# A macaron block on one core: the half-sequence count packed into the tile's row word, and the first list's pads sent with every second tile

## The chip, the cores and the metric

The kernel runs on one core of a Trainium2 chip. The core has five engines that run their own instruction streams and meet only through semaphores: TensorE (PE), VectorE (DVE), ScalarE (ACT), GpSimd (POOL) and SyncE (SP). SP computes nothing; in this kernel it issues most of the transfers, and every one of its instructions, register work too, runs one after another. The metric is the time of one execution in microseconds; lower is better. It is given as the median of several runs, and one further execution was taken with the profiler.

## The reference

The input is 4 sequences of 1024 tokens with 128 channels. Three residual steps follow each other: a mixture-of-experts feed-forward step, a linear recurrence over the tokens, and the same feed-forward step again.

```python
x = x + 0.5 * ffn(layernorm(x))          # 8 experts, each token goes to its best 2
x = x + lru(layernorm(x))                # complex diagonal recurrence over 1024 tokens
x = x + 0.5 * ffn(layernorm(x))          # same weights as the first

# ffn: logits = x @ router_w.T + router_b; top-2 experts, softmax over the two
# one expert: h = x @ w1[e].T + b1[e]; h1, h2 = split(h); (silu(h1) * h2) @ w2[e].T + b2[e]
```

Only the two chosen experts of each token enter the result, so 8192 token-expert pairs are computed in each feed-forward step, out of 32768.

## The kernel before

Each feed-forward step f (0 or 1) sorts its pairs by expert. GpSimd writes each token's row, with its destination and weight, to the region of its expert in a table in HBM (`rows_dram`, 128 rows for each of its indirect transfers). A region holds rows of one expert, in the order in which tokens come. A tile is 256 rows of one region; there are 39 tiles in each step, and tiles are taken in the order in which the rows they need are ready. Rows become ready by half sequences (8 of them): a tile's entry in the tile list tells its expert, its first row, and how many half sequences must have landed.

VectorE computes that list as one number for each tile, packed as half count, row and expert, and takes it apart (`tile_list`, lines 966 to 982) into `tex_i` (expert), `half_i` (half sequences) and `toff_i` (row). The first step has one list for all 39 tiles. The second has two: one for tiles 0 to 16 from three sequences, and one for tiles 17 to 38, which is made while the first is worked on. This document calls the 39 tiles of the first step the first list, and tiles 0 to 16 of the second step the second list.

For each tile, SP's `load` (lines 428 to 457) reads the row and the half count into registers, waits until that many halves have landed (`s_rows`, raised by GpSimd at line 516), waits until TensorE has finished the tile four before (`s_up`, since `xt_t` has four buffers), issues the transposing transfer that brings the 256 rows into `xt_t` (line 440), and the small one that brings destinations and weights into `meta` (line 444). A value read into a register is one load from memory, one register computation and one check of its bounds.

Behind the last row of each region, up to 255 rows of a tile would hold old data. So SP also writes one block of empty rows (a pad) at the end of each of the 8 regions, where the count is known, and one behind all regions (`pad`, `pad_end`, lines 419 to 426). Pads go out between loads: in the first step with tiles 4 to 11, one with each tile; in the second with tiles 9 to 16, after a wait for the final counts (`s_ends`, line 447). Tile 21 is the first that can be cut short, and its load waits until all nine pads have landed (line 436).

TensorE works on a tile in four quarters: 6 matmuls of a quarter of the first layer (lines 1509 to 1511, `up`) and, beside it, 6 of the second layer of the tile two before (lines 1531 to 1533, `down`). The result of `up` goes to a ring of six PSUM banks (four banks in the second list), where ScalarE takes the gate (line 680) and VectorE the product (line 1259); a bank can be used again when VectorE's product of its last user is done. ScalarE scales the result of `down` by the weights into `yout` (line 698, eight buffers), and GpSimd scatters it to HBM with two indirect transfers for each tile (line 546). GpSimd works in one order: 42 row transfers first, then in the first step for each tile the two of `yout` and two more of rows, until all rows are sent; after tile 11 it reports the last half sequence as landed. A tile's result can only go into its `yout` buffer when the tile eight before has been sent.

VectorE also works through other tasks between the products of a tile: in the first step the tables of the recurrence, in the second the routing of the last sequence, which ends in the counts that the pads wait for and in the list for tiles 17 to 38.

Of the kernel before, what the change touches and what calls it, by code (L numbers as in the profile page):

```python
# [8 lines left out]
I32 = mybir.dt.int32  # L9
ACT = mybir.ActivationFunctionType  # L10
ALU = mybir.AluOpType
# [6 lines left out]
NE, HID, TOPK = 8, 512, 2  # L18
HB = HID // P
SLOT = 256  # L20
NTILE = TOPK * TOK // SLOT + NE - 1
REG = TOK + SLOT
# [11 lines left out]
STEP = 4  # L34
# [8 lines left out]
HALVES = 2 * BATCH  # L43
# [6 lines left out]
AT_HALF = 1 << 19  # L50
NOWHERE = HALVES * AT_HALF + NE * NE * REG + NE - 1
ALL_SENT = (TOPK * GT * (BATCH - 2) - AHEAD_2 - 1) // 2
LATE_SENT = max(BURSTS)
HALF = SEQ // 2
CHUNK = 4
NC = SEQ // CHUNK
# [4 lines left out]
def macaron_block(nc, x, nu_log, theta_log, b_re, b_im, c_re_t, c_im_t, d_vec, gamma_log,  # L61
                  router_t, router_b, w1_t, b1_t, w2_t, b2, out):
    ctx = ExitStack()
    with ctx:
        def sb(name, shape, dt=FP32):
            return ctx.enter_context(nc.sbuf_tensor(name, shape, dt))
# [83 lines left out]
        unused = sb("unused", [P, 4])  # L150
        toff_i = sb("toff_i", [SEGS, 2, NTILE], I32)
        tex_i = sb("tex_i", [SEGS, 2, NTILE], I32)
        half_i = sb("half_i", [1, 2, NTILE], I32)
        pad_i = sb("pad_i", [P, 2, NE], I32)
        needed_i = sb("needed_i", [P, LATE, NE], I32)
        needed = sb("needed", [P, LATE, NE])
# [223 lines left out]
        def _(sp):  # L380
# [32 lines left out]
            for f in range(2):  # L413
# [5 lines left out]
                def pad(e):  # L419
                    row0 = sp.value_load(pad_i[0:1, f, e:e + 1], min_val=0, max_val=NE * REG - SLOT)  # L420
                    sp.dma_start(rows_dram[f][bass.ds(row0, SLOT), :].rearrange("(p r) w -> p r w", r=2),
                                 padrow[:, :, :]).then_inc(s_pad, 16)
# [5 lines left out]
                def load(t, n, dma):  # L428
                    if f > 0 and t == KNOWN:

                        sp.wait_ge(s_tab, 3)
                    row0 = sp.value_load(toff_i[0:1, f, t:t + 1], min_val=0, max_val=NE * REG)  # L432
                    halves = sp.value_load(half_i[0:1, f, t:t + 1], min_val=1, max_val=HALVES)  # L433
                    sp.wait_ge(s_rows[f], halves)
                    if t == FIRST_OF[HALVES - 1]:

                        sp.wait_ge(s_pad, 16 * (NE + 1) * (f + 1))

                    wait(sp, s_up[HB - 1], n(1 - STEP))
                    sp.dma_start_transpose(xt_t[:, t % STEP, :, :], halves_dram[f][bass.ds(row0, SLOT), 0:2 * P])\  # L440
                        .then_inc(s_xt[t % STEP], 16)

                    wait(sp, s_ysent[t % OUTS], 32 * sent_before(f, t + OUTS - METAS, OUTS))
                    sp.dma_start(meta[:, t % METAS, :, :],  # L444
                                 rows_dram[f][bass.ds(row0, SLOT), P:].rearrange("(r p) w -> p r w", p=P))\
                        .then_inc(s_meta[t % STEP], 16)
                    if f > 0 and t == KNOWN - NE:

                        sp.wait_ge(s_ends, 1)
                    first_pad = STEP if f == 0 else KNOWN - NE  # L450
                    if first_pad <= t < first_pad + NE:
                        pad(t - first_pad)
                    if t == STEP:
                        pad_end()
                    if f > 0 and t == RANKED + 2:
                        second_row(1, LATE)
# [296 lines left out]
        def _(dve):  # L753
# [213 lines left out]
            def tile_list(n, f):  # L967
# [2 lines left out]
                dve.wait_ge(s_listed, n + 1)  # L970
                yield from linked(V.tensor_copy(entry_i[:, lo:hi], list_row(n)[:, lo:hi]))
                ins = V.tensor_scalar(tex_i[:, f, lo:hi], entry_i[:, lo:hi], NE - 1, None, ALU.bitwise_and)
                V.tensor_scalar(half_i[:, f, lo:hi], entry_i[0:1, lo:hi], AT_HALF.bit_length() - 1, None,
                                ALU.logical_shift_right)
                V.tensor_scalar(toff_i[:, f, lo:hi], entry_i[:, lo:hi], NE.bit_length() - 1,
                                AT_HALF // NE - 1, ALU.logical_shift_right, ALU.bitwise_and).then_inc(s_tab, 1)
                yield from linked(ins)
                yield from linked(V.tensor_scalar(of_expert[:, lo:hi], tex_i[:, f, lo:hi], expert_at[:, :], None,
                                                  ALU.is_equal))
# [653 lines left out]
```

## Time and profile before

| what | value |
|---|---|
| median of 3 runs | 509.63 us (508.66 to 513.56) |
| the profiled execution | 510.1 us |
| its span, first to last instruction | 508.4 us |
| TensorE busy | 443.3 us, 87% of the span |
| VectorE busy | 427.9 us, 84% |
| ScalarE busy | 344.2 us, 68% |
| GpSimd busy | 304.4 us, 60% |

The span lies 1.7 us below the profiled execution's own time; the rest lies around the program. A tile stage takes most of each feed-forward step: the first tile's products start at 57.5 us in the first step and at 317.9 us in the second, and the stages end near 222 us and 489 us. Between them lie the recurrence and the second routing. Register work, waits and the issue of transfers are not counted as busy in the table; on SP they are nearly all there is, so SP is read from the chain of waits and from the order of time of its issues (the engine is called SPq there).

### The profile page before, as it was taken

What the parts mean: (1) busy time and instruction counts of PE and PEld (TensorE: products, weight loads), DVE (VectorE), ACT (ScalarE), POOL (GpSimd) and SP (SyncE); (2) the same over time, 40 slices, a digit from 0 to 9 for tenths busy, and PEclk for the clock granted to TensorE, in tenths of its full rate; (3) what the DMA queues carried; (4) which work ended last, traced back from release to release, by engine and by line L of the source; (5) the groups of instructions that cost most, each with busy time, mean ns of one, the idle gap of its engine ahead of it and who ended that gap; (6) DMA issues with size and microseconds to landing.
All of it is one profiled execution on the core that took longest, in us unless ns stands there. A gap on an engine that the chain in (4) does not pass through costs nothing.

```text
span 508.4 us, 15697 instructions
## 1 busy us (share of the span) xinstructions
PE 443.3 (87%) x4586; PEld 393.6 (77%) x4586; DVE 427.9 (84%) x1406; ACT 344.2 (68%) x786; POOL 304.4 (60%) x307
## 2 busy tenths in 40 slices
PE   6782599999999999999889893999999999999940
PEld 2772389879999999975888892798888899999940
DVE  8988999889999997769999898589987777777773
ACT  4896179778888888865143641877678888888830
POOL 1077778877777777560001777777677775444470
PEclk9555699999999999999999996799999999999985
DMA  7971444344324433153001223453344343333176
GB/s 259 386 214 52 116 107 101 98 100 90 88 72 93 93 67 67 44 193 146 1 0 54 90 63 91 98 123 72 86 109 107 90 96 81 54 57 64 38 249 248
DMA packets 91662, 54.12 MB, mean 106 GB/s; under 512 B 70924, under 2 KB 81950, under 8 KB 91584
## 3 DMA queue, kind: packets, MB, share of 16 engines
q1 hardware_dynamic: 82496, 36.18, 27.9%
q0 software_dynamic: 9088, 16.94, 11.3%
q8 instruction: 44, 0.72, 0.6%
q14 instruction: 34, 0.28, 0.2%
HBM read 17.25 MB, written 23.24 MB: 80 GB/s over the span
## 4 chain that ended last, share of the span: by engine, by line
PE 52%; DVE 18%; SPq 14%; issue 6%; DMA 6%; ACT 3%; POOL 0%; DVEq 0%; POOLq 0%; ACTq 0%
PE bank L1509 10%; PE bank L1511 9%; PE bank L1510 9%; SPq L440 5%; PE bank L1531 5%; PE bank L1532 5%; PE bank L1533 4%; PE bank L1365 2%; DMA xt_t<-rows 2%; PE bank L1484 2%; SPq L432 2%; SPq L433 2%; PE bank L1480 2%; DVE xres L1143 2%; SPq L444 2%
## 5 line engine op out<-in xcount | busy, mean ns | idle before, releaser
L546 POOL DMA_INDIRECT y<-yout,meta x156 | 164.7, 1056 | 79.7 <-ACT yout L698 37.9
L529 POOL DMA_INDIRECT rows<-rows,slot_i x128 | 137.6, 1075 | 110.9 <-DVE slot_i L930 72.3
L1259 DVE SCALAR_TENSOR_TENSOR wst<-bank,bias,wst 128x256 f32<-128x256 f32 x312 | 149.3, 481 | 45.9 <-ACT wst L680 43.8
L1509 PE MATMUL bank<-xt_t,w1h 128*128 128x256 f16 x624 | 172.1, 276 | 13.1 <-DMA xt_t<-rows 11.5
L680 ACT ACTIVATE wst<-bank,bias 128x256 f32<-128x256 f32 x312 | 145.8, 473 | 52.1 <-PE bank L1511 45.2
L1511 PE MATMUL bank<-xt_t,w1l 128*128 128x256 f16 x624 | 172.0, 276 | 0.0
L1510 PE MATMUL bank<-xt_t,w1h 128*128 128x256 f16 x624 | 172.0, 276 | 0.0
L1531 PE MATMUL bank<-w2h,wst 128*128 x624 | 121.3, 219 | 0.2
L1533 PE MATMUL bank<-w2h,wst 128*128 x624 | 120.0, 219 | 0.0
L1532 PE MATMUL bank<-w2l,wst 128*128 x624 | 120.0, 219 | 0.0
L1265 DVE TENSOR_TENSOR wst<-wst 128x512 f16<-128x512 f32 x156 | 107.8, 691 | 3.7 <-ACT wst L688 3.6
L688 ACT CAST wst<-wst 128x512 f16<-128x512 f32 x156 | 95.3, 611 | 17.0 <-DVE wst L1259 15.3
L1509 PEld LDWEIGHTS bank<-xt_t,w1h 128*128 x624 | 61.7, 99 | 21.2 <-issue 16.3
L1511 PEld LDWEIGHTS bank<-xt_t,w1l 128*128 x624 | 61.7, 99 | 7.9
L1531 PEld LDWEIGHTS bank<-w2h,wst 128*128 128x128 f16 x624 | 60.9, 98 | 6.5 <-issue 2.8
L1510 PEld LDWEIGHTS bank<-xt_t,w1h 128*128 x624 | 61.8, 99 | 4.2
L594 ACT ACTIVATE xn<-xres,shift,rstd 128x128 f32<-128x128 f32 x96 | 38.2, 481 | 38.5 <-DVE shift L854 38.5
L1532 PEld LDWEIGHTS bank<-w2l,wst 128*128 128x128 f16 x624 | 60.9, 98 | 3.1
L1533 PEld LDWEIGHTS bank<-w2h,wst 128*128 128x128 f16 x624 | 61.0, 98 | 0.0
L698 ACT ACTIVATE yout<-bank,meta 128x128 f32<-128x128 f32 x156 | 48.6, 363 | 2.5 <-PE bank L1533 2.3
L1365 PEld LDWEIGHTS bank<-rwt,xnt 128*128 128x128 f32 x128 | 21.7, 263 | 2.2 <-issue 2.1
L1365 PE MATMUL bank<-rwt,xnt 128*128 128x8 f32 x128 | 21.8, 308 | 1.3 <-ACT xnt L608 1.3
(235 smaller groups left out, 483.2 us busy)
## 6 DMA issues: line engine op xcount, KB each, us to landing
rows<-rows SPq DMA_DIRECT2D x16, 256.0 KB, 3.3
yin<-y SPq DMA_DIRECT2D x8, 512.0 KB, 5.7
wst<-in_w_t SPq DMA_DIRECT2D x6, 512.0 KB, 8.3
y<-yout,meta POOLq DMA_INDIRECT x156, 3.0
rows<-padrow SPq DMA_DIRECT2D x18, 130.0 KB
xres<-in_x SPq DMA_DIRECT2D x8, 256.0 KB, 5.1
yin<-in_w_t SPq DMA_DIRECT2D x4, 512.0 KB, 7.1
rows<-rows,slot_i POOLq DMA_INDIRECT x128, 2.3
```

What stands on the lines that cost most here:

```text
L529: pool.indirect_dma_start(out=rows_dram[f], out_offset=bass.IndirectOffsetOnAxis(ap=slot_i[:, k, f, g, t:t + 1], axis=0), in_=rows[:, k, g ...
L546: pool.indirect_dma_start(out=y_dram[f], out_offset=bass.IndirectOffsetOnAxis(ap=meta_i[:, t % METAS, r, 0:1], axis=0), in_=yout[:, t % OU ...
L680: nc.scalar.activation(gate[:, j, :], up_bank(f, t, j)[:, 0:SLOT], ACT.Silu, scale=1.0 / WS, bias=bias[:, j, t:t + 1]).then_inc(s_gate[j], 1)
L688: nc.scalar.copy(acth[:, t % BUFS, 2 * half:2 * half + 2, :], act[:, 2 * half:2 * half + 2, :]).then_inc(s_acth[half], 1)
L1259: V.scalar_tensor_tensor(act[:, j, :], up_bank(f, t, j)[:, SLOT:], bias[:, HB + j, t:t + 1], gate[:, j, :], ALU.add, ALU.mult).then_inc(s_ ...
L1265: V.tensor_tensor(actl[:, t % BUFS, h2, :], act[:, h2, :], acth[:, t % BUFS, h2, :], ALU.subtract).then_inc(s_actl[half], 1)
L1509: T.matmul(o, w1h[:, bass.ds(at, P)], xt_t[:, t % STEP, 0, :], start=True, stop=False)
L1510: T.matmul(o, w1h[:, bass.ds(at, P)], xt_t[:, t % STEP, 1, :], start=False, stop=False)
L1511: ins = T.matmul(o, w1l[:, bass.ds(at, P)], xt_t[:, t % STEP, 0, :], start=False, stop=True)
L1531: T.matmul(o, acth[:, t % BUFS, c, rs], w2h[:, bass.ds(at, P)], start=False, stop=False)
L1532: T.matmul(o, acth[:, t % BUFS, c, rs], w2l[:, bass.ds(at, P)], start=False, stop=False)
L1533: ins = T.matmul(o, actl[:, t % BUFS, c, rs], w2h[:, bass.ds(at, P)], start=False, stop=(c == HB - 1 and r == 1))
```

## The change

The half count and the row of a tile are no longer taken apart by VectorE. It writes both as one word into `toff_i`, by one shift, and `half_i` goes. SP reads that word once, masks the row out of it, checks the row's bound, shifts the half count out of it, and waits for it as before. The first step's pads go out with tiles 5, 7, ... 19 in place of 4, 5, ... 11. The one block behind all regions stays with tile 4. The second step's pads stay where they are.

```diff
+ROWS_UP = AT_HALF // NE
...
-        half_i = sb("half_i", [1, 2, NTILE], I32)
...
-                    row0 = sp.value_load(toff_i[0:1, f, t:t + 1], min_val=0, max_val=NE * REG)
-                    halves = sp.value_load(half_i[0:1, f, t:t + 1], min_val=1, max_val=HALVES)
-                    sp.wait_ge(s_rows[f], halves)
+                    found = sp.value_load(toff_i[0:1, f, t:t + 1], min_val=ROWS_UP, max_val=HALVES * ROWS_UP + NE * REG)
+                    row0 = sp.snap(nc.s_assert_within(found & (ROWS_UP - 1), 0, NE * REG))
+                    sp.wait_ge(s_rows[f], sp.snap(found >> (ROWS_UP.bit_length() - 1), min_val=1, max_val=HALVES))
...
-                    first_pad = STEP if f == 0 else KNOWN - NE
-                    if first_pad <= t < first_pad + NE:
-                        pad(t - first_pad)
+                    first_pad, apart_by = (STEP + 1, 2) if f == 0 else (KNOWN - NE, 1)
+                    if t in range(first_pad, first_pad + apart_by * NE, apart_by):
+                        pad((t - first_pad) // apart_by)
...
-                V.tensor_scalar(half_i[:, f, lo:hi], entry_i[0:1, lo:hi], AT_HALF.bit_length() - 1, None,
-                                ALU.logical_shift_right)
-                V.tensor_scalar(toff_i[:, f, lo:hi], entry_i[:, lo:hi], NE.bit_length() - 1,
-                                AT_HALF // NE - 1, ALU.logical_shift_right, ALU.bitwise_and).then_inc(s_tab, 1)
+                V.tensor_scalar(toff_i[:, f, lo:hi], entry_i[:, lo:hi], NE.bit_length() - 1, None,
+                                ALU.logical_shift_right).then_inc(s_tab, 1)
```

On SP, the load of the first list's tile 0 (the other 77 loads change in the same way; `ISA` is a register computation or a check, `REGISTER_ALU` one register operation):

```order
 L432 TENSOR_LOAD toff_i [waits s_tab]
 L432 ISA x2
-L433 TENSOR_LOAD half_i
-L433 ISA x2
+L433 REGISTER_ALU x2
+L433 ISA
+L434 REGISTER_ALU
 L440 ISA [waits s_rows0]
 L440 DMA_TRANSPOSE xt_t<-rows 128x2x256
```

One load from memory, one computation and one check make room for three register operations and one check.

On SP, what stands between the two transfers of the first list's tile 4 and the transposing one of tile 5, before:

```order
L444 DMA meta<-rows 128x2x2
L420 TENSOR_LOAD pad_i
L420 ISA x2
L421 ISA
L421 DMA rows<-padrow 128x260
L425 DMA rows<-padrow 128x260
L432 TENSOR_LOAD toff_i
L432 ISA x2
L433 TENSOR_LOAD half_i
L433 ISA x2
L440 ISA [waits s_up3,s_rows0]
L440 DMA_TRANSPOSE xt_t<-rows 128x2x256
```

and of the change:

```order
L444 DMA meta<-rows 128x2x2
L425 DMA rows<-padrow 128x260
L432 TENSOR_LOAD toff_i
L432 ISA x2
L433 REGISTER_ALU x2
L433 ISA
L434 REGISTER_ALU
L440 ISA [waits s_up3,s_rows0]
L440 DMA_TRANSPOSE xt_t<-rows 128x2x256
```

The first region's pad, with its own load from memory, has moved behind tile 5; from there on it is pad, no pad, pad, up to tile 19. The other engines keep their order, but that VectorE has one small instruction fewer in each of its three lists.

## Rows read from the trace of the kernel before

**Rows 1.** The page: the chain that ended last, by engine.

```profile
PE 52%; DVE 18%; SPq 14%; issue 6%; DMA 6%; ACT 3%; POOL 0%; DVEq 0%; POOLq 0%; ACTq 0%
```

**Rows 2.** TensorE in order of time: start, duration, instruction [idle before, released by].

```profile
73.89 0.27 PE L1509 MATMUL bank<-xt_t,w1h 128*128 128x256 f16 x1
...
109.39 0.28 PE L1509 MATMUL bank<-xt_t,w1h 128*128 128x256 f16 x1 [1.04 <-DMA xt_t<-rows]
...
215.33 0.27 PE L1509 MATMUL bank<-xt_t,w1h 128*128 128x256 f16 x1
...
359.04 0.27 PE L1509 MATMUL bank<-xt_t,w1h 128*128 128x256 f16 x1
...
373.53 0.28 PE L1509 MATMUL bank<-xt_t,w1h 128*128 128x256 f16 x1 [0.82 <-DMA xt_t<-rows]
...
404.32 0.27 PE L1509 MATMUL bank<-xt_t,w1h 128*128 128x256 f16 x1
```

**Rows 3.** SP's issues in order of time: start, duration, transfer.

```profile
72.36 1.23 SPq L440 DMA_TRANSPOSE xt_t<-rows  x1
...
105.67 1.23 SPq L440 DMA_TRANSPOSE xt_t<-rows  x1
...
108.85 1.34 SPq L440 DMA_TRANSPOSE xt_t<-rows  x1
...
147.62 1.21 SPq L440 DMA_TRANSPOSE xt_t<-rows  x1
...
360.43 1.23 SPq L440 DMA_TRANSPOSE xt_t<-rows  x1
...
388.19 1.22 SPq L440 DMA_TRANSPOSE xt_t<-rows  x1
```

**Rows 4.** The chain of waits around the load of tile 8: start, duration, what.

```profile
86.19 0.27 SPq L433
...
86.48 0.15 SPq L433
...
86.69 0.02 SPq L433
...
86.80 0.04 SPq L440
...
88.79 0.28 SPq L420
...
89.91 0.27 SPq L432
```

**Rows 5.** SP's waits, 130 to 150 us: in total, times, longest.

```profile
SPq L440 <- POOLq L516: 5.1, 1, 5.1
```

**Rows 6.** GpSimd's row transfers, 78 to 96 us and 96 to 148 us: busy, mean ns.

```profile
L529 POOL DMA_INDIRECT rows<-rows,slot_i x6 | 8.7, 1453 | 1.8 <-issue 1.8
...
L529 POOL DMA_INDIRECT rows<-rows,slot_i x19 | 19.5, 1024 | 5.8 <-issue 3.7 <-DMA y<-yout,meta 1.5 <-PE bank L1511 0.6
```

**Rows 7.** Three stretches: busy PE, PEld, DVE, ACT, POOL; clock; DMA share; GB/s.

```profile
78.00:96.00 18.00, 17.19 (x207) 15.76 (x204) 17.10 (x50) 15.09 (x39) 14.66 (x10) 1.00 0.41 98
96.00:148.00 52.00, 50.85 (x604) 46.09 (x603) 46.44 (x139) 42.16 (x98) 40.42 (x39) 1.00 0.40 89
...
360.00:370.00 10.00, 9.69 (x111) 8.14 (x109) 9.58 (x34) 6.33 (x17) 7.28 (x7) 1.00 0.38 96
```

**Rows 8.** VectorE, GpSimd and ScalarE in order of time, single rows.

```profile
58.56 5.21 DVE L996 SCALAR_TENSOR_TENSOR w2l<-yin,w2h 128x1024 f16<-128x1024 f32 x4
...
147.91 0.99 POOL L546 DMA_INDIRECT y<-yout,meta  x1 [0.30 <-issue]
...
150.57 0.37 ACT L698 ACTIVATE yout<-bank,meta 128x128 f32<-128x128 f32 x1
...
319.10 3.19 ACT L594 ACTIVATE xn<-xres,shift,rstd 128x128 f32<-128x128 f32 x8 [4.70 <-DVE shift L854]
...
367.52 0.48 DVE L1259 SCALAR_TENSOR_TENSOR wst<-bank,bias,wst 128x256 f32<-128x256 f32 x1
```

## The prediction

> **What bounds the kernel now.** I read the chain of waits first. It gives 52% of the span to TensorE, 18% to VectorE and 14% to SP's queue [rows 1]. SP computes nothing, so the question is where its 14% lie. The chain in order of time puts them into two stretches: the first list's loads up to tile 12, and the second list's loads from tile 10, both of them the stretches in which pads go out.
>
> Then TensorE in order of time. The reader should look at the starts of tiles. Rows 2 hold, in this order, the first product of tiles 4, 12 and 38 of the first list and of tiles 9, 12 and 19 of the second step. From tile 12 to tile 38 of the first list pass 105.94 us, 4.075 for each of 26 tiles: that is TensorE when it is fed. From tile 4 to tile 38 pass 141.44 us where 34 fed tiles take 138.55: 2.9 us are lost, and the wait of 1.04 us for `xt_t` ahead of tile 12 is one piece of it [rows 2]. In the second step tiles 9 to 19 take 45.28 us where ten fed tiles take 40.75: 4.5 us more, the 0.82 us ahead of tile 12 among them. A part of these 4.5 us is work for the second list of tiles (lines 1394 and 1407), which stays.
>
> Then SP's issues. Rows 3 hold the transposing transfers of tiles 5, 12, 13 and 23 of the first list and of tiles 10 and 16 of the second. With a pad behind each, seven loads take 33.31 us, 4.76 each; in the second list six take 27.76 us, 4.63 each; the load of tile 13, with no pad ahead of it, comes after 3.18 us [rows 3]. A fed tile takes 4.075. So SP is too slow for TensorE while each load carries a pad, and fast enough without. It starts with tiles in hand (`xt_t` has four buffers), and that is why TensorE begins to wait only late in the stretch.
>
> **The price of one load.** Reading the half count is a load from memory at 86.19, a computation at 86.48 and a check at 86.69 that ends at 86.71 [rows 4]; the next instruction could follow at about 86.76, so 0.57 us go. Three register operations and a check come. No row of this queue shows such an operation alone. The nearest cheap one is the address computation of 0.04 us at 86.80, the nearest dear one the computation of 0.15 us at 86.48, and a pause of 0.03 to 0.05 us stands between any two. Cheap, the four cost 3 x 0.08 + 0.06 = 0.30 us; dear, 3 x 0.20 + 0.07 = 0.67 us. The saving is 0.27 us for each load, or at the other end a loss of 0.10. I take the cheap end: a mask and a shift are one operation each, as the address is, while the computation of 0.15 us tests two bounds.
>
> **First list.** A pad costs SP 1.12 us, from 88.79 to the next load at 89.91 [rows 4]. Two loads with one pad then take 2 x (3.18 - 0.27) + 1.12 = 6.94 us, where TensorE takes 8.15. At the dear end they take 7.68. SP stays ahead at both ends, so all of the 2.9 us lost between tiles 4 and 38 can come back. The pads themselves, and the wait for them ahead of tile 21, cost nothing: the last one now goes out two loads ahead of that wait, and TensorE by then has three tiles in hand.
>
> What is late next is GpSimd. Tile 23 is the first that needs all half sequences, and its load stood 5.1 us in front of GpSimd's report [rows 5]; it went out at 147.62 [rows 3]. GpSimd does not wait for TensorE there: it has rows left to send until then, back to back with pauses of 0.3 us [rows 6], so the report comes when it did. From that issue to the first product I allow the 3.72 us that tile 12 needed (105.67 to 109.39, rows 2 and 3), which gives 151.3. Tile 23 began at 109.39 + 11 x 4.075 = 154.2 and would now begin at 151.3. The gain of 2.9 us just fits, with nothing to spare by this row.
>
> One more wait appears. ScalarE scales tile 19 at 150.57, into the buffer of tile 11, whose second transfer GpSimd began at 147.91 for 0.99 us [rows 8]. Moved 2.9 us ahead, ScalarE comes at 147.7 and waits 1.2 us and the landing. Behind it in its order stand the gates of the next tile, and VectorE's products wait for those. I price it at nothing, since TensorE has six banks, 6.1 us of quarter tiles, before it meets one that is not yet free; if that cover were gone it would cost those 1.2 to 2 us.
>
> The start of the list gains nothing: tile 0 comes a load's saving earlier, but VectorE is at the second layer's weights until 58.56 + 5.21 = 63.77 [rows 8], and TensorE stops for its first products in tile 1 either way. At most 0.3 us.
>
> **Second list.** Here each load keeps its pad. From the load of tile 10 on, SP is late, and the step falls from 4.63 to 4.36 us, still over 4.075. So SP's savings come out at TensorE one for one: eight loads, tiles 10 to 17, 8 x 0.27 = 2.2 us of the 4.5. Tile 11 alone cannot take its part at once: its first quarter needs the bank of tile 10, whose product ends at 367.52 + 0.48 = 368.00 [rows 8], and VectorE is busy for 9.58 of the 10 us there [rows 7]. The waits behind it (0.82 us ahead of tile 12, rows 2) leave room to make that up. At the dear end, 8 x 0.10 = 0.8 us are lost; nothing else in the list moves.
>
> The start of this list: the first load is on the path, but ScalarE normalises the last sequence from 319.10 to 322.29 before its first gate [rows 8], with a VectorE result before that, and neither moves. I count 0.2 us, between 0 and 0.6. One VectorE instruction fewer per list I count at nothing: there the chain goes on through the row word, which still has to be made.
>
> **Sum.** 2.9 + 2.2 + 0.2 = 5.3 us. The profiled execution took 510.1 us, so 504.8; the median of the runs lies 0.5 below it, so **504.3 us**, 1.0% under 509.63. What a measurement tells from no change here is about 1%, or 504.5: the forecast sits at that border.
>
> **A rule against it.** GpSimd's row transfers took 1453 ns in the mean from 78 to 96 us and 1024 ns from 96 to 148 us [rows 6]; VectorE was busy for 95% of the first stretch and 89% of the second [rows 7]. If VectorE, better fed, fills 96 to 110 us as it did the time before, some eight transfers take 0.43 us more: 3.4 us, and the first list gains nothing. The Trainium skill ("SBUF — State Buffer", section "SBUF: two separate sides") says that a VectorE instruction in a two-port mode locks GpSimd out while it writes descriptors. By that rule the total would be the 507.2 of the first rival; the two rows agree with it in sign, and no row here shows which VectorE instruction held the port. I stay with 1024 ns, because from tile 12 on, at 109 us, TensorE was fed without a break, VectorE had its full work with it, and 39 of the 52 us behind the mean of 1024 ns are of that kind.
>
> **The rivals.**
> - GpSimd binds. Its report slips by about 3 us, tile 23 starts where it did, and only the second list gains: 509.6 - 2.4 = 507.2. For it: a fit with nothing to spare, and rows 6 and 7. Against it: the fed stretch inside the same mean. Chance 0.20.
> - The register operations are dear. Then only the spread pads gain, 2.9 less the 0.8 of the second list: 507.5. For it: no row shows the operation. Chance 0.08.
> - Slower. Pads now go out with tiles up to 19, until about 73.89 + 12 x 4.075 = 123 us (tile 16 starts, a buffer of `xt_t` is free for tile 19), where the last stood ahead of tile 12's load at 105.67; and GpSimd's transfers beside pads stay at 1453 ns: from 96 to 124 us that is 21 transfers at 1.02 + 0.3 us, 0.43 more for each, 9 us. Tile 23's load goes out at 156.6, tile 23 starts at 160.3 instead of 154.2, and with 2.4 gained later the kernel takes 513.3. It ends slower than before once that load goes out after 152.9 us. Against it: pads still went out from 96 to 105 us, inside the faster mean. Chance 0.04.
> - Both stretches are held by something that the rows don't show, and the time stays at 509.6, within 1 us. Chance 0.07.
> - More than the sum: SP's load from memory often takes longer than 0.27 us, and one such load fewer then saves more; the second list could give back 3.5 of its 4.5 us, and with 3.2 and 0.4 elsewhere the time is 502.5. Chance 0.11.
>
> The forecast itself, 503.3 to 505.3, has 0.50.
>
> **How the numbers follow.** The range has to leave out no more than 2 in 10. From 502.4 to 507.7 it takes in the forecast, the better case but its edge, the dear operations and most of GpSimd's slip; left out are no change, the slower case and tails. Faster by over 1% (under 504.5): 0.11 from the better case, two thirds of the forecast's 0.50, and some of the tails: 0.48. Slower by over 1%, above 514.7: the outer part of the slower case and scatter, as one of the three runs before took 513.56: 0.03. Within 1%: 0.49.
>
> **What the next profile would show.** If the steps hold: SP's loads come every 2.9 us where nothing stops them, the chain no longer runs through SP from tile 0 to tile 12 of the first list, no wait for `xt_t` like the one ahead of tile 12 is left there, and tile 38 of the first list starts near 212.4 us. The load of tile 23 still waits for GpSimd and goes out near 147.6 us. In the second list the loads of tiles 10 to 16 come every 4.36 us, and SP stays in the chain there. Wrong would be: three register operations that together exceed 0.5 us; a load of tile 23 after 149 us; ScalarE's wait for a `yout` buffer showing up as a wait of TensorE; or a second list whose waits for `xt_t` only become waits for VectorE.

## The result

The changed kernel takes 509.51 us (median of 20 runs, 504.43 to 512.05). The kernel before, run beside it, takes 512.68 us (median of 20, 508.11 to 516.16). The ratio is 0.994, with an interval of 0.991 to 0.997: faster by 0.6%, some 3.1 us. The prediction was 504.3 us, 5.3 us below its base of 509.6. The measured time lies outside the range, 502.4 to 507.7.

The profiled execution of the changed kernel took 511.19 us with a span of 509.5 us. Lines behind `tile_list` have moved up by two (L1509 is now L1507, L1265 is L1263).

SP has left the chain of waits: 2% where it had 14% [rows 1]. GpSimd (POOL) has come into it with 6%. The page after:

```profile
PE 57%; DVE 19%; DMA 6%; issue 6%; POOL 6%; ACT 3%; SPq 2%; DVEq 0%; POOLq 0%; ACTq 0%
```

TensorE in order of time (start, duration, instruction): the first products of tiles 12, 23 and 38 of the first list and of tiles 9 and 19 of the second step. Tile 12 has no wait for `xt_t` ahead of it, and tile 38 starts 2.6 us earlier than in [rows 2]. Tiles 9 to 19 of the second step take 43.77 us, 1.5 less than there.

```profile
106.42 0.27 PE L1507 MATMUL bank<-xt_t,w1h 128*128 128x256 f16 x1
...
151.54 0.28 PE L1507 MATMUL bank<-xt_t,w1h 128*128 128x256 f16 x1 [0.20 <-DMA xt_t<-rows]
...
212.75 0.27 PE L1507 MATMUL bank<-xt_t,w1h 128*128 128x256 f16 x1
...
361.61 0.27 PE L1507 MATMUL bank<-xt_t,w1h 128*128 128x256 f16 x1
...
405.38 0.27 PE L1507 MATMUL bank<-xt_t,w1h 128*128 128x256 f16 x1
```

SP's transposing issues, tiles 12, 13 and 23 of the first list and tiles 10 and 16 of the second. Tile 12's load now goes out 8.4 us earlier than in [rows 3], and tile 23's at the same time as there, since GpSimd still sets it.

```profile
97.32 1.25 SPq L440 DMA_TRANSPOSE xt_t<-rows  x1
...
100.26 1.23 SPq L440 DMA_TRANSPOSE xt_t<-rows  x1
...
147.71 2.07 SPq L440 DMA_TRANSPOSE xt_t<-rows  x1
...
362.12 1.22 SPq L440 DMA_TRANSPOSE xt_t<-rows  x1
...
389.91 1.25 SPq L440 DMA_TRANSPOSE xt_t<-rows  x1
```

The new register operations in the chain, in a load of the second list (start, duration, what): the two operations of the mask's line take 0.04 us each, the check 0.02 and the shift 0.04, and from the first of them to the wait on L366 pass 0.32 us. The second reading that they replace took 0.57 us, 0.27 of it the load from memory [rows 4].

```profile
379.91 0.04 SPq L433
...
380.00 0.04 SPq L433
...
380.08 0.02 SPq L433
...
380.14 0.04 SPq L434
...
380.23 0.02 SPq L366
```

**Where the gain went.** The first list is over for the rest of the program when SP may load its outputs. The first of these loads (`yin`) starts, before and after (SP's queue: start, duration, transfer):

```profile
220.78 2.22 SPq L481 DMA_DIRECT2D yin<-y  x4
```

```profile
222.51 1.54 SPq L481 DMA_DIRECT2D yin<-y  x2
```

TensorE begins the last tile 2.6 us earlier, and the list ends 1.7 us later. From there to tile 0 of the second list pass 97.1 us in both, so nothing behind it makes up for that. The chain of the changed kernel ahead of this load shows GpSimd alone: its transfers of results, the pauses between them, and two stretches put down to a landing. In GpSimd's own order of time there are only pauses of 0.3 us between its transfers from 187 us on, but for one of 0.91 us ahead of 202.28.

```profile
196.84 1.47 POOL y L546
198.31 0.30 issue
198.61 1.46 POOL y L546
200.08 0.30 issue
200.38 3.02 DMA y<-yout,meta
...
211.71 0.98 POOL y L546
...
221.62 0.87 POOL y L546
222.51 0.34 SPq L481
```

The kernel before ends this list otherwise. There GpSimd had caught up, and stood waiting for ScalarE's results ahead of tiles 34 to 36 (the first transfers of tiles 34 and 36, idle before in brackets):

```profile
212.44 0.98 POOL L546 DMA_INDIRECT y<-yout,meta  x1 [1.80 <-ACT yout L698]
...
220.58 0.98 POOL L546 DMA_INDIRECT y<-yout,meta  x1 [1.80 <-ACT yout L698]
```

In the changed kernel ScalarE has scaled tile 36 by 217.73 us, and GpSimd comes to it 3.9 us later (before: 0.3):

```profile
217.10 0.63 ACT L698 ACTIVATE yout<-bank,meta 128x128 f32<-128x128 f32 x2
```

```profile
221.62 0.98 POOL L546 DMA_INDIRECT y<-yout,meta  x1 [0.30 <-issue]
```

GpSimd's transfers of results from 148 to 200 us (busy, mean ns | idle before), before and after: fewer in the same time, and 0.11 us longer each.

```profile
L546 POOL DMA_INDIRECT y<-yout,meta x38 | 40.1, 1056 | 12.8 <-issue 8.6 <-DMA y<-yout,meta 2.4 <-PE bank L1511 0.9
```

```profile
L546 POOL DMA_INDIRECT y<-yout,meta x34 | 39.7, 1167 | 12.9 <-issue 7.9 <-DMA y<-yout,meta 3.9 <-ACT yout L698 0.5
```

The mean hides two kinds. GpSimd's rows and those of VectorE's subtraction `act_low` (L1263), the changed kernel from 191 us on: each of the two transfers begins 0.1 us after a subtraction has begun, and takes 1.47 us.

```profile
191.53 1.47 POOL L546 DMA_INDIRECT y<-yout,meta  x1 [0.30 <-issue]
193.30 1.47 POOL L546 DMA_INDIRECT y<-yout,meta  x1 [0.30 <-PE bank L1509]
```

```profile
191.44 0.69 DVE L1263 TENSOR_TENSOR wst<-wst 128x512 f16<-128x512 f32 x1
...
193.22 0.69 DVE L1263 TENSOR_TENSOR wst<-wst 128x512 f16<-128x512 f32 x1 [0.29 <-ACT wst L688]
```

Eight us earlier a transfer begins 0.44 us ahead of a subtraction and takes 0.99:

```profile
183.66 0.99 POOL L546 DMA_INDIRECT y<-yout,meta  x1 [0.30 <-issue]
```

```profile
184.10 0.68 DVE L1263 TENSOR_TENSOR wst<-wst 128x512 f16<-128x512 f32 x1
```

The theory from these rows (A, and L for its second half): the first list ends when GpSimd has sent its results; a transfer that begins while VectorE subtracts waits for the rest of that subtraction; and the better fed TensorE is, the more of GpSimd's transfers fall there. The rivals were the traffic of the spread pads, the density of VectorE's work whatever it is, and a chance of this one profile.

### The profile page after: what moved, and what is told of

It reads as the page before. It is cut to its first block, busy times and chain, and to the rows that moved or that the text cites. A ratio compares the mean times of both kernels' runs of the same rounds, so it can differ in the third digit from the quotient of the medians.

```text
span 509.5 us, 15772 instructions
## 1 busy us (share of the span) xinstructions
PE 444.6 (87%) x4586; PEld 394.3 (77%) x4586; DVE 425.3 (83%) x1403; ACT 340.6 (67%) x786; POOL 307.0 (60%) x307
## 3 DMA queue, kind: packets, MB, share of 16 engines
q1 hardware_dynamic: 82496, 36.18, 28.2%
## 4 chain that ended last, share of the span: by engine, by line
PE 57%; DVE 19%; DMA 6%; issue 6%; POOL 6%; ACT 3%; SPq 2%; DVEq 0%; POOLq 0%; ACTq 0%
PE bank L1507 11%; PE bank L1509 11%; PE bank L1508 11%; PE bank L1529 5%; PE bank L1530 5%; PE bank L1531 5%; POOL y L546 5%; DMA xt_t<-rows 2%; PE bank L1482 2%; PE bank L1363 2%; PE bank L1478 2%; DMA y<-yout,meta 2%; PE bank L1459 1%; DVE bn L829 1%; PE bank L1523 1%
## 5 line engine op out<-in xcount | busy, mean ns | idle before, releaser
L546 POOL DMA_INDIRECT y<-yout,meta x156 | 168.1, 1077 | 75.6 <-issue 32.6
L1507 PE MATMUL bank<-xt_t,w1h 128*128 128x256 f16 x624 | 172.5, 276 | 9.7 <-DMA xt_t<-rows 8.2
L1509 PE MATMUL bank<-xt_t,w1l 128*128 128x256 f16 x624 | 172.3, 276 | 0.0
L1263 DVE TENSOR_TENSOR wst<-wst 128x512 f16<-128x512 f32 x156 | 107.4, 689 | 4.7 <-ACT wst L688 4.5
L1507 PEld LDWEIGHTS bank<-xt_t,w1h 128*128 x624 | 61.9, 99 | 17.7 <-issue 12.8
L1509 PEld LDWEIGHTS bank<-xt_t,w1l 128*128 x624 | 61.9, 99 | 7.9
L1348 PE MATMUL bank<-ident,xn 128*128 128x128 f32 x96 | 17.0, 318 | 6.3 <-ACT xn L594 6.3
L1363 PEld LDWEIGHTS bank<-rwt,xnt 128*128 128x128 f32 x128 | 20.6, 253 | 2.3 <-issue 2.1
```

The source lines that it names most:

```text
L546: pool.indirect_dma_start(out=y_dram[f], out_offset=bass.IndirectOffsetOnAxis(ap=meta_i[:, t % METAS, r, 0:1], axis=0), in_=yout[:, t % OU ...
L1263: V.tensor_tensor(actl[:, t % BUFS, h2, :], act[:, h2, :], acth[:, t % BUFS, h2, :], ALU.subtract).then_inc(s_actl[half], 1)
L1507: T.matmul(o, w1h[:, bass.ds(at, P)], xt_t[:, t % STEP, 0, :], start=True, stop=False)
L1509: ins = T.matmul(o, w1l[:, bass.ds(at, P)], xt_t[:, t % STEP, 0, :], start=False, stop=True)
```

## The experiments

**Each part alone (e1, e2).** e1 is the changed kernel with the old pad rule (shown), e2 the kernel before with the new one (the same edit the other way round):

```
-                    first_pad, apart_by = (STEP + 1, 2) if f == 0 else (KNOWN - NE, 1)
-                    if t in range(first_pad, first_pad + apart_by * NE, apart_by):
-                        pad((t - first_pad) // apart_by)
+                    first_pad = STEP if f == 0 else KNOWN - NE
+                    if first_pad <= t < first_pad + NE:
+                        pad(t - first_pad)
```

> The packed word alone; the first list's pads go out with tiles 4 to 11 as before. Theory A (the first list now ends when GpSimd has made its transfers, so what SyncE gains there is given back; the second list keeps some 1.5 us): 0.2 to 0.5% faster than before; TensorE waits for xt_t at tile 12 by under 1 us, tile 38 of the first list starts at 213 to 214 us, and the list's end (the first load of yin) does not come before 221 us. Rival B (the pads that are spread over tiles 5 to 19 are what cost the list's end, through their traffic beside GpSimd's row transfers): with the pads back at tiles 4 to 11 the first load of yin comes at 219 us and the kernel is 0.8 to 1% faster than before.

> The pads with every second tile alone; the half and the row are still read by two loads and two register writes. Theory A: TensorE loses its wait at tile 12, the list's end is GpSimd's and comes at 221 to 222.5 us, the second list is as before: within 0.3% of before. Rival B (the spread pads slow GpSimd): 0.3 to 0.6% slower than before, since the second list gives nothing back.

e1: 510.12 us, ratio 0.997 (0.993 to 1.001). e2: 512.52 us, ratio 1.001 (0.998 to 1.005). In both, TensorE goes from tile 4 to tile 12 of the first list in 32.55 us, the time of eight fed tiles: either part alone frees it. The first load of `yin` comes at 222.60 us in e1 and 220.76 us in e2. The rival is out: with the pads back at tiles 4 to 11 the list ends as late as with both parts. Two of Theory A's bounds were missed: tile 38 starts at 212.84 us in e1, below 213, and e2's list ends at 220.76, below 221. What time there is seems to come from the word, in the second list: tiles 9 to 19 take 45.23 us in e1 and 46.52 in e2. That isn't shown: both intervals include no change, and the shortest of five profiles of the kernel before has 45.28 us there.

**GpSimd with less to send (e3, e4).** With these inputs nine transfers of the first list carry only pads. They go out of the changed kernel (e3) and of the kernel before (e4), and the counts that others wait for are lowered to match:

```
+EMPTY = {(24, 1), (29, 1), (33, 1)} | {(t, r) for t in (36, 37, 38) for r in range(2)}
...
                     if r == 1:
                         apart(t, 0, n)
+                    if f == 0 and (t, r) in EMPTY:
+                        continue
                     pool.indirect_dma_start(
```

> The changed kernel without nine of GpSimd's 78 y transfers in the first list, those whose 128 rows are all pads with these inputs (second halves of tiles 24, 29 and 33, and tiles 36 to 38), so that nothing of the output is lost. Theory A: GpSimd catches up by tile 35, the first load of yin comes at 217.5 to 219 us in place of 222.5, and the kernel is 3.5 to 5 us faster than the changed one: a ratio to before of 0.984 to 0.988. Rival B (GpSimd is not what ends the list; TensorE or ScalarE's lag is): at most 2 us better than the changed kernel, a ratio of 0.990 to 0.994.

> The kernel before without the same nine transfers of GpSimd. Theory A: before, TensorE's waits had left GpSimd time to catch up by tile 33, so only the two transfers of tile 36 that stand ahead of the list's end go: the first load of yin at 218.5 to 220 us in place of 220.8, a ratio of 0.995 to 0.998. Rival B (GpSimd is as much the bound before as after): 3 us or more, a ratio of 0.994 or lower.

e3: 506.72 us, ratio 0.991 (0.987 to 0.995). e4: 511.14 us, ratio 0.999 (0.995 to 1.002). Less for GpSimd is worth some 2.8 us to the changed kernel by the medians (1.5 by the ratios, whose intervals overlap), and about 1.4 to the kernel before, where the interval includes no change. e3's ratio lies in Rival B's range, and its list's end, 219.49 us, is past Theory A's 219, so e3 by itself doesn't decide. e4's list ends at 219.37 us, as Theory A had it; its ratio lies above that theory's 0.998. e3's profile shows why it fell short: TensorE waited at tile 23 (first row, idle before in brackets), because the load that GpSimd releases went out at 149.96 us there, and the list's end moved with it (second row, SP). That is the slip that the prediction's first rival spoke of; in the changed kernel it didn't come.

```profile
153.14 0.28 PE L1515 MATMUL bank<-xt_t,w1h 128*128 128x256 f16 x1 [1.45 <-DMA xt_t<-rows]
```

```profile
219.49 2.22 SPq L487 DMA_DIRECT2D yin<-y  x4
```

**The same kernels again (e5, e6, e10 to e12, e15, e16).** No edit; more profiles of the kernel before (four) and of the changed one (three).

> The kernel before, unchanged, profiled a second time, since the runs of before lie between 507.7 and 517.4 us and the prediction stood on one of 510.1. Theory A (the spread comes from where GpSimd's transfers fall in the first list): in a run of 512 us or more the first load of yin comes at 222 us or later, and more than 4 of some 37 transfers between 148 and 200 us take over 1.25 us. Rival B (the spread is made elsewhere): the first load of yin comes at 220.4 to 221.2 us whatever the time, and the difference lies between it and the second list or in that list.

> The changed kernel, unchanged, profiled a second time. Theory A (GpSimd ends the first list): TensorE starts tile 38 at 212.5 to 214.5 us and yet the first load of yin comes at 221 us or later, with GpSimd without a rest until then. Rival B (the first profile was an odd one): the first load of yin at 218 to 219.5 us.

> The changed kernel, unchanged, profiled a third time, to see which stretches repeat. Theory S (the first list's end loses some 2 us to before in every run and tiles 9 to 19 of the second list gain 1.5 to 3 us; the rest of a run's time is made by the stretch between the lists): first load of yin at 222.2 to 222.8 us, tiles 9 to 19 in 43 to 44.5 us, the stretch from the first load of yin to tile 0 of the second list 95 to 98.5 us. Rival: one of the first two lies outside these bounds.

> The kernel before, profiled a third time. Theory S: first load of yin at 220 to 221.2 us, tiles 9 to 19 of the second list in 45 to 47 us, the stretch between the lists anywhere from 95 to 98.5 us. Rival: the first list's end moves by more than 1 us with the run.

> The changed kernel, profiled a fourth time: as for the third, Theory S: first load of yin at 222.2 to 222.8 us, tiles 9 to 19 of the second list in 43 to 44.5 us; a run of 508 us or less is short because the stretch between the lists or the first list is, and not the second list. Rival: a run of that time has a second list shorter by 2 us or more.

> The kernel before, profiled a fourth time. If the run takes over 512 us, Theory S1: the first load of yin comes at 222 us or later (GpSimd in the first list); Theory S2: the first list is as in the other profiles and tiles 9 to 19 of the second list take 47.5 us or more; Theory S3: the stretch between the lists takes 98.5 us or more. Under 512 us it tells nothing new: 220 +- 1, 45 to 47 and 96 to 97.5 us.

> The kernel before, profiled a fifth time, with the same three theories as for the fourth: S1, the first load of yin at 222 us or later; S2, tiles 9 to 19 of the second list in 47.5 us or more; S3, the stretch between the lists 98.5 us or more.

With the first profile of each, and with e9, e13 and e14 from below, in order of tile 12's start (times from the rows of each trace, us; slow is over 1.25 us, among the transfers of results that begin from 148 to 200 us):

| profile | run | tile 12 | tile 38 | first `yin` | behind tile 38 | slow transfers, 148 to 200 us |
|---|---|---|---|---|---|---|
| before, e16 | 512.35 | 109.97 | 215.77 | 221.22 | 5.45 | 3 of 37 |
| before, first | 510.1 | 109.39 | 215.33 | 220.78 | 5.45 | 4 of 37 |
| before, e15 | 512.04 | 108.19 | 214.57 | 221.26 | 6.69 | 10 of 35 |
| before, e11 | 508.80 | 107.60 | 213.67 | 219.58 | 5.91 | 9 of 35 |
| before, e5 | 511.87 | 107.41 | 213.57 | 220.27 | 6.70 | 12 of 34 |
| changed, e10 | 508.76 | 106.51 | 212.31 | 220.78 | 8.47 | 12 of 35 |
| changed, e12 | 510.64 | 106.51 | 212.62 | 221.09 | 8.47 | 13 of 34 |
| changed, e6 | 512.00 | 106.43 | 212.70 | 222.46 | 9.76 | 11 of 33 |
| changed, first | 511.19 | 106.42 | 212.75 | 222.51 | 9.76 | 12 of 33 |
| before + bank, e13 | 511.63 | 108.98 | 214.91 | 220.36 | 5.45 | 0 of 39 |
| changed + bank, e14 | 509.4 | 106.49 | 212.29 | 217.74 | 5.45 | 0 of 38 |
| changed + bank, e9 | 504.86 | 106.51 | 212.44 | 217.89 | 5.45 | 0 of 39 |

5.45 us behind tile 38 is the least in the table, where GpSimd had caught up, and so what TensorE and ScalarE need; what lies above it is GpSimd's lateness. The kernel before reaches it when TensorE had waited long at tile 12, and not when it had waited less. The changed kernel has 3.0 to 4.3 us on top in all four profiles. e5 ran 511.87 us, just short of what Theory A spoke of, and tells against it at that place: 12 slow transfers, and the list still ended at 220.27 us. e6 met Theory A. Of Theory S three bounds were missed: e10 and e12 end the list at 220.8 and 221.1 us, below 222.2, and e11 at 219.6, below 220. So the list's end does move by over 1 us from run to run, in both kernels; the times of tiles 9 to 19 all lay within bounds. In the mean the first `yin` comes at 220.62 us before (five) and at 221.71 us after (four); tiles 9 to 19 of the second step take 46.07 and 43.61 us, tiles 0 to 9 take 41.30 and 42.10. None of S1 to S3 was met by a run above 512 us: e15 and e16 are a little long in several stretches.

**The subtraction cut short (e7), and VectorE filled up again (e8).** From tile 12 of the first list on, e7 subtracts 8 columns of 256 in each quarter; the low part of the other columns is left out of these tiles' results. e8 leaves out the same and adds a second copy of two of the four products, which read PSUM:

```
+                cols = slice(0, 8 if f == 0 and t >= 12 else SLOT)
-                V.tensor_tensor(actl[:, t % BUFS, h2, :], act[:, h2, :], acth[:, t % BUFS, h2, :],
+                V.tensor_tensor(actl[:, t % BUFS, h2, cols], act[:, h2, cols], acth[:, t % BUFS, h2, cols],
...   (e8 only, in activate)
+                if f == 0 and t >= 12 and j % 2 == 1:
+                    V.scalar_tensor_tensor(again, up_bank(f, t, j)[:, SLOT:], bias[:, HB + j, t:t + 1],
+                                           gate[:, j, :], ALU.add, ALU.mult)
```

> The changed kernel with VectorE's subtraction act_low cut from 256 to 8 columns per half from tile 12 of the first list on; the low part of the activations of these tiles is left out (stale values stand there). Theory L (a transfer of GpSimd takes some 1.46 us in place of 0.98 when it falls on this subtraction, whose two inputs both lie in SBUF): between 148 and 200 us at most 2 of some 34 transfers take over 1.25 us (12 of 33 in the changed kernel), GpSimd catches up, the first load of yin comes at 217.5 to 219.5 us, and the kernel is 3 to 5 us faster than the changed one: a ratio to before of 0.984 to 0.989. Rival Q (the traffic in the DMA queues makes them slow): 8 or more stay slow, the ratio stays at 0.992 to 0.996.

> The same as the run with the subtraction cut to 8 columns, low part left out as there, but VectorE makes the product of the second and fourth quarter of these tiles twice (the second copy goes to an unused tile), an instruction with one input in PSUM, so that VectorE is nearly as busy as in the changed kernel. Theory L (the two SBUF inputs matter): still at most 2 slow transfers between 148 and 200 us, the first load of yin at 217.5 to 220 us, a ratio of 0.984 to 0.990. Rival D (any dense VectorE slows GpSimd): 6 or more slow ones and the first load of yin at 221 us or later, a ratio of 0.992 to 0.996.

e7: 505.10 us, ratio 0.989 (0.985 to 0.992). e8: 506.92 us, ratio 0.991 (0.988 to 0.995). Neither has one slow transfer between 148 and 200 us. The sums of busy time from 148 to 200 us, the changed kernel, e7 and e8: VectorE (DVE) falls from 47.06 to 36.29 us, and stands at 45.92 again in e8.

```profile
sum 52.00, PE 51.80 PEld 47.84 DVE 47.06 ACT 41.35 POOL 39.41; mean PE 25.90 PEld 23.92 DVE 23.53 ACT 20.67 POOL 19.70
```

```profile
sum 52.00, PE 52.00 PEld 48.40 DVE 36.29 ACT 43.70 POOL 38.26; mean PE 26.00 PEld 24.20 DVE 18.15 ACT 21.85 POOL 19.13
```

```profile
sum 52.00, PE 52.00 PEld 48.40 DVE 45.92 ACT 44.05 POOL 37.78; mean PE 26.00 PEld 24.20 DVE 22.96 ACT 22.03 POOL 18.89
```

The first load of `yin`, the same in e7 and e8, comes 4.8 us ahead of the first profile of the changed kernel:

```profile
217.71 2.23 SPq L481 DMA_DIRECT2D yin<-y  x4
```

So it is not VectorE's density (rival D), nor the traffic (rival Q), but this one instruction. e8's ratio, 0.991, just misses Theory L's 0.990; its list's end and its count of slow transfers do not.

**A version with nothing left out (e9), and the change without GpSimd in its way (e13, e14).** From tile 12 of the first list on, the product stays in its PSUM bank, so that the subtraction has one input in PSUM (ScalarE's cast reads the product there too). TensorE takes the bank back after the subtraction. The two ring banks of the last pair trade places so that a pair can be read at once.

```
+        def act_half(f, t, half, cols=slice(0, SLOT)):
+            if not in_bank(f, t):
+                return act[:, 2 * half:2 * half + 2, cols]
+            at = (0, 2, 6)[up_turn[f, t, 2 * half] // 2]
+            return banks[:, at:at + 2, SLOT:]
...
-                            pe.wait_ge(s_act[j_before], f_before * NTILE + t_before + 1)
+                            pe.wait_ge(s_actl[j_before // 2] if in_bank(f_before, t_before) else s_act[j_before],
+                                       f_before * NTILE + t_before + 1)
```

> A version with nothing left out: the changed kernel, but from tile 12 of the first list on VectorE's product stays in its PSUM bank, so that the subtraction act_low takes one input from PSUM and one from SBUF; TensorE takes a bank back after the subtraction, not after the product. Theory L (two SBUF inputs of VectorE hold GpSimd up): at most 2 slow transfers of some 36 between 148 and 200 us, the first load of yin at 217.5 to 219.5 us, a ratio to before of 0.984 to 0.990, so better than the changed kernel's 0.994. Rival R (the banks, held longer, become the bound): TensorE starts tile 38 after 214.5 us, the first load of yin is not before 221 us, the ratio 0.993 or higher.

> The kernel before with the product kept in its bank from tile 12 of the first list on, and nothing of the change. Theory A (with GpSimd out of the way the first list ends with TensorE): tile 38 starts at 213.5 to 215.5 us, the first load of yin comes some 5.4 us behind it at 219 to 221 us, so this is as fast as before or up to 0.3% faster, a ratio of 0.996 to 1.001. Rival B (GpSimd's slow transfers cost the kernel before as much as the changed one): the first load of yin before 218.5 us, a ratio of 0.991 to 0.994.

> The changed kernel with the product in its bank, again, on the chip of the run before it. Theory A: the change is worth its 5 us here (2 to 3 in the first list, 2 in the second): a ratio to before of 0.987 to 0.990, and 4 to 5.5 us below the kernel before with the product in its bank. Rival B: only 2 us or less below it, those of the second list.

e9: 507.07 us, ratio 0.990 (0.985 to 0.995). The same kernel again in e14: 506.75 us, ratio 0.992 (0.988 to 0.995). On the kernel before (e13): 510.77 us, ratio 0.9985 (0.996 to 1.001). This version leaves nothing out, and its two medians lie below those of the kernel before and of the changed one (509.51), though its intervals overlap the changed kernel's. GpSimd's transfers in e9, 148 to 200 us, and two of them beside the subtraction (now L1275), which had begun 0.03 and 0.29 us earlier: 0.98 us all the same.

```profile
L558 POOL DMA_INDIRECT y<-yout,meta x40 | 39.5, 989 | 14.0 <-issue 9.0 <-ACT yout L710 2.9 <-PE bank L1522 1.2
```

```profile
189.89 0.98 POOL L558 DMA_INDIRECT y<-yout,meta  x1 [0.30 <-issue]
...
198.29 0.98 POOL L558 DMA_INDIRECT y<-yout,meta  x1 [0.30 <-issue]
```

```profile
189.86 0.69 DVE L1275 TENSOR_TENSOR wst<-bank,wst 128x512 f16<-128x512 f32 x1
...
198.00 0.69 DVE L1275 TENSOR_TENSOR wst<-bank,wst 128x512 f16<-128x512 f32 x1
```

e13 against e14 is the change measured with GpSimd out of the way, on one chip: 510.77 to 506.75 us, 4.0 us (3.4 by the two ratios). The list's end shows what the first list gives then, e13 and e14:

```profile
220.36 2.23 SPq L493 DMA_DIRECT2D yin<-y  x4
```

```profile
217.74 2.23 SPq L493 DMA_DIRECT2D yin<-y  x4
```

That is 2.6 us. Theory A's words for e13 held. e14's ratio, 0.992, missed its 0.987 to 0.990, and 4.0 us stand at the lower edge of its 4 to 5.5; in e14's profile tiles 9 to 19 of the second list took 1.2 us more than in e9's.

## Why the prediction was wrong

**The price of one load** held. The added operations take 0.32 us where the estimate was 0.30. The load of tile 13 goes out 2.94 us behind that of tile 12, where it was 3.18 [rows 3]: 0.24 us saved, where 0.27 was forecast. Loads 10 to 16 of the second list take 28.2 us in the mean of five profiles before and 26.7 in that of four after, 0.25 us less for each, though the four lie from 25.8 to 27.8: a step of 4.45 us in the mean, where 4.36 was forecast. The dear register operations are out.

**The first list: TensorE did what was said, and the sum was wrong.** Tile 38 was to start near 212.4 us and starts at 212.3 to 212.75. The load of tile 23 was to go out near 147.6 us and does at 147.6 to 147.8; the fit had nothing to spare and held but for 0.3 us by which tile 23 comes late in the first profile. The step that failed is the one that took TensorE's gain for the list's: the 2.9 us entered the sum because SP stays ahead. What was late next was looked for at tile 23 and not at the list's end. There GpSimd has to have sent its results. In the profile that the prediction read it had time in hand (the waits of 1.8 us for ScalarE). After the change TensorE is 2.6 us earlier at tile 38, slow transfers hold GpSimd, 12 from 148 to 200 us where there were 4, and it comes to tile 36 3.9 us behind ScalarE. The rows on GpSimd's pace stood in the prediction [rows 6, 7], with a rival that cost the first list all it had. That rival, at 507.2 us and a chance of 0.20, named the right engine, but at the wrong place: tile 23 did not slip, the end did, in the mean by 1.1 us past where it was before. Of the signs that the prediction named for being wrong in the first list none came, as none of them looked at the list's end.

**The rule that was weighed** was set aside, rightly for the stretch that was looked at and wrongly for the one behind it. The forecast kept 1024 ns for the row transfers from 96 to 148 us, because VectorE had its full work in most of that stretch. They took 1027 after the change:

```profile
L529 POOL DMA_INDIRECT rows<-rows,slot_i x20 | 20.5, 1027 | 6.1 <-issue 5.2 <-DMA y<-yout,meta 0.6 <-PE bank L1509 0.3
```

The transfers that grew longer are those of results from 148 to 200 us, 1167 ns where they took 1056, and no term of the sum had them. The measured transfers depend on where they start, not on how busy VectorE is: e8 keeps VectorE busy for 88% of 148 to 200 us and has none slow. The Trainium skill ("SBUF — State Buffer", section "SBUF: two separate sides") counts a VectorE instruction with two SBUF inputs among those that hold the shared port, against a GpSimd instruction that reads SBUF, and says that the one that starts first keeps it for the whole instruction while the other waits. The trace agrees where the subtraction starts first: the transfer takes 1.47 us when the subtraction has begun 0.1 us earlier, 0.99 when it begins later, 0.98 with one input in PSUM. It doesn't agree where the transfer starts first: the subtraction that begins inside it takes 0.68 us, no longer than others.

**ScalarE's wait for a `yout` buffer** was priced at nothing, with 1.2 to 2 us if the cover were gone. It came, twice (ScalarE in order of time, idle before in brackets), at tiles 17 and 19. For the second row the profile names nothing that ended the wait; by the program it was for tile 11's second transfer, which GpSimd began at 147.82 us for 1.12:

```profile
141.38 0.63 ACT L698 ACTIVATE yout<-bank,meta 128x128 f32<-128x128 f32 x2 [2.07 <-DMA y<-yout,meta]
...
151.30 0.63 ACT L698 ACTIVATE yout<-bank,meta 128x128 f32<-128x128 f32 x2 [2.59 <-issue]
```

TensorE's six banks did cover it. But VectorE then runs behind and works with hardly a rest until it has caught up, at intervals of 1.77 us, and GpSimd's 1.47 + 0.30 us is the same 1.77: the two fall into step, as the rows from 191 us on show. I read the chain as GpSimd late, ScalarE waits, VectorE dense, GpSimd later. The nine profiles of the two kernels agree with it. Two of the kernel before, the first and e16, have no such wait of ScalarE at tiles 14 to 24, and 4 and 3 slow transfers; its other three wait 2.5 to 3.0 us at tile 19, as the four of the changed kernel do (2.2 to 2.6), and all seven have 9 to 13. The row of e5:

```profile
151.76 0.63 ACT L698 ACTIVATE yout<-bank,meta 128x128 f32<-128x128 f32 x2 [2.95 <-DMA y<-yout,meta]
```

That the wait of ScalarE sets it off is still argued, not shown: no run took this wait away alone. If it does, the step that failed has a second half, the wait priced at nothing because TensorE was covered.

**The second list** was put at 2.2 us, and 0.2 for its start. Tiles 9 to 19 gave 2.5 us in the mean of the profiles. Tiles 0 to 9 lost 0.8, nearly all of it before tile 3. What holds them is open. The 0.2 us for the start didn't show: 97.0 us pass from the first load of `yin` to tile 0 in the mean, before and after.

**The base.** 509.63 us was the median of three runs; 20 runs gave 512.68. Five profiles put the loss of TensorE between tiles 4 and 12 at 1.0 to 3.5 us (33.54 to 36.05 us against 32.55 fed). The profile that gave 2.9 was near the upper end; the mean is 2.1.

**What stays open.** By the profiles the change is worth about half a microsecond (1.1 us lost in the first list, 1.7 gained in the second, spans of 509.3 and 508.9 us in the mean), by the runs 3 us. Seven of the 20 runs of the changed kernel lie from 504.4 to 508.0 us, where the versions of the changed kernel without slow transfers have their medians, and none of its four profiles is among these; none of the five of before is above 512.4, where 11 of its 20 runs lie. Runs in which GpSimd's transfers miss the subtractions would explain the first; none has been seen in a trace. So the 1.1 us are what the first list lost in the profiles, and what it lost or gained in a median run is not known. Nor do the runs alone say how much of the miss is GpSimd's: with it out of the way (e13, e14) the change is worth 4.0 us, 3.4 by the ratios, against 3.1, and not the 5.3 forecast. What is left of the miss there would be, by my estimate, two terms that were sized by one profile: TensorE's loss, 2.1 us in the mean where 2.9 stood, and the second list, 1.7 where 2.4 stood.

## What to carry to other kernels

When a wait is removed, follow the stage to its end and ask which engine has to be empty there: an engine that was hidden because another one waited has lost that time too. Before a sum is made from one execution, see from several how much the stretch that it rests on varies. And where GpSimd issues transfers beside VectorE, look at pairs of rows: which VectorE instruction had begun when a long transfer started says more than how busy VectorE was.

## What was not expected of the hardware

GpSimd's transfer of 128 rows takes 0.98 us, or some 1.47 us (1.52 at most, in e16) when it begins while a VectorE subtraction of 0.69 us with both inputs in SBUF has most of its time to go; it takes 0.99 us where the subtraction begins inside it (183.66). In the two pairs from 191 us on, the transfer ends 0.87 and 0.86 us behind the subtraction. VectorE pays nothing in these rows: the subtraction takes 0.68 us where it begins inside a transfer (184.10) and 0.69 where it began before one (191.44). The same subtraction with one input in PSUM takes 0.69 us, and no transfer of e9, e13 and e14 from 148 to 200 us takes over 1.09.
